# Spreading the first tile's expert selection over the last sixteen pairs of a fused transformer block

## The chip, the cores and the metric

The kernel runs on one core of one Trainium2 chip. The metric is the device time of one execution in microseconds, here the median of three runs: 599.81 us (599.3 to 600.5). One further execution was taken with the hardware profiler. Its core span is 598.2 us and its own time 600.0 us, so 1.8 us lie around the span.

The engines are called TensorE (PE; its weight loads are PEld), VectorE (DVE), ScalarE (ACT), GpSimd (POOL) and SyncE (SP, which issues the DMAs). Each works through its own list of instructions in order, and waits on semaphores where it needs another engine.

## The reference

Eight images are cut into patches, embedded and joined with 128 text tokens: 8 x 192 tokens of 256 features. Then comes one block of causal attention (16 heads of 64, two null keys, distance bias), and one feed-forward block that adds a dense part and a part from 1024 small experts:

```python
h = jnp.concatenate([tokens_of_patches, txt], axis=1)            # 8 x 192 x 256
h = h + attention(layernorm(h))                                   # 16 heads, out @ Wout
x = layernorm(h)
q = (x @ W_q.T).reshape(b, t, 2, 4, 64)                           # 4 retrieval heads, 2 halves
sim = jnp.einsum('pbthn,hkpn->pbthk', q, keys)                    # 64 keys in each half
scores_xy, idx_xy = jax.lax.top_k(sim, 8)
all_scores = scores_xy[0][..., :, None] + scores_xy[1][..., None, :]   # 8 x 8 candidates
scores, pk = jax.lax.top_k(all_scores.reshape(b, t, h, 64), 8)
w = silu(jnp.einsum('btd,bthkd->bthk', x, down_embed[indices]) * softmax(scores))
h = h + silu(x @ W_up.T) @ W_down.T + jnp.einsum('bthk,bthkd->btd', w, up_embed[indices])
```

## The kernel before

The 1536 tokens are 12 tiles of 128. Three stages follow one another.

**The start** (up to about 63 us) loads, embeds and normalises all tiles.

**The pair loop** is written out for 32 steps k = 0 to 31, numbered `pair(k, ...)` on each engine. A group is three tiles, or two images; a pair is two heads; k counts the 8 pairs of each of the 4 groups. One step does parts of several pairs at once, so that the chain within a pair is spread: TensorE projects the queries and keys of k + 4 (`project_qk`), transposes the probabilities of k (`probs_T`, two halves b = 0, 1), projects the values of k + 1 (`project_v`), transposes the queries and keys of k + 3 (`qk_T`), makes the scores of k + 2 (`scores`) and applies the probabilities of k (`values`). VectorE takes bias and row minima of k + 1 (`row_min`), divides its probabilities by their sums (`row_factor`, `divide`), scales k + 3 (`qk_scale`), copies the transposed probabilities of k (`probs_copy`) and sums squares (`qk_norms`). ScalarE takes exponentials (`exps`) and empties PSUM banks. GpSimd makes inverse norms and the bias (`inv_norms`, `pair_bias`). In the last steps the parts for k + 4, k + 3 and so on fall away, as no later pair is left: from k = 28 on there is no `project_qk`, from 29 on no `qk_T`.

**The tiles.** Then every tile goes through the output projection (`out_projection`, 8 matmuls), the norm of the second block (`ffn_hid`, `ffn_stats`, `ffn_mean`, `ffn_norm`), a transpose (`f_T`), the key scores (`key_scores`), the selection on VectorE (`key_tops`, `candidates`, `key_indices`, `best_pairs`, `without_best`, `chosen_pairs`, `chosen_rows`, `pair_counts`, `key_distances`, `ranks`), the probabilities on GpSimd (`probabilities`, `counts`), the dots with all experts (`expert_dots`, `gates`, `silu`, `weights`) and the dense and expert outputs. `step(t, ...)` handles tile t and starts tiles t + 1 and t + 2. What tiles 0 and 1 need before `step(0)` is put into the last four steps of the pair loop, by the argument `tile` (0 to 3 for k = 28 to 31): the output projections of tiles 0 and 1 in k = 28 and 29, `f_T` and `key_scores` of tile 0 in k = 29, its tops, indices and best pairs in k = 30, the rest of its selection and `expert_dots` in k = 31, and there also the key scores of tile 1. `step(-1)` and `step(0)` on TensorE then begin with `dense_up(0)` (two halves) and the output projection of tile 2.

The order on each engine is the order in the code; nothing reorders it. Only the waits decide when an instruction runs.

Of the kernel before, what the change touches and what calls it, by code (L numbers as in the profile page):

```python
# [11 lines left out]
P = 128  # L12
TILES = B * N // P
GROUPS = 4
# [24 lines left out]
def build_program(nc, patches, txt, vec, tokW, rows, Wq, Wkv, null_k, null_v, Wout, WupT, WdownT, Wr, keysT,  # L39
# [7 lines left out]
    with ctx:  # L47
# [41 lines left out]
        sim = sb("sim", [P, 2, 2, RH, NKEY])  # L89

# [4 lines left out]
        def early(*shape):  # L95
# [7 lines left out]
            elif len(shape) == 3:  # L103
# [17 lines left out]
        Wq_sb = tmp("Wq_sb", [P, DC, INNER])  # L121
        Wkv_sb = tmp("Wkv_sb", [P, DC, 2 * INNER])
        dist = tmp("dist", [QB, SC])
        slope = tmp("slope", [QB, HEADS])
        aT_all = tmp("aT_all", [P, DC, TILES * P])
        xnT_all = tmp("xnT_all", [P, DC, TILES * P])
# [20 lines left out]
        act = tmp("act", [P, 2, FC, P])  # L147
        pxy = tmp("pxy", [P, RH, EX, NKEY])
        wT = tmp("wT", [P, EC, P])
        top = tmp("top", [P, 2, RH, TOPK])  # L150
        tix = tmp("tix", [P, 2, RH, TOPK], u32)
        tixf = tmp("tixf", [P, RH, TOPK])
        tiy = tmp("tiy", [P, RH, TOPK], fp16)
        cand = tmp("cand", [P, RH, TOPK, TOPK])
        cand2 = tmp("cand2", [P, RH, TOPK, TOPK])
        best = tmp("best", [P, RH, TOPK])
        chosen = tmp("chosen", [P, RH, TOPK, TOPK])
        count = tmp("count", [P, RH, TOPK])
        epx = tmp("epx", [P, 2, RH * (EX + NKEY + TOPK * TOPK + TOPK)])
        ntop = tmp("ntop", [P, 2, RH])  # L160
        nbest = tmp("nbest", [P, RH])
# [3 lines left out]
        over = tmp("over", [P, RH, TOPK])  # L165
        chov = tmp("chov", [P, RH, TOPK, TOPK])
        ohx = tmp("ohx", [P, RH, EX, TOPK])
        dif = tmp("dif", [P, RH, NKEY, TOPK], fp16)
        nr = tmp("nr", [P, RH, NKEY + EX], fp16)
# [39 lines left out]
                      "f_tix", "f_cnt", "f_ohx", "f_rz", "f_dl", "f_over", "f_mean"))  # L209

# [80 lines left out]
        def _(pool):  # L291
# [130 lines left out]
            def negatives(t):  # L422
                wait_alone(pool, f_sel, t * SEL_LEN + SEL_TOP, "pool")
                nc.gpsimd.tensor_scalar(ntop[:], top[:, :, :, 0:1].rearrange("p a h k -> p a (h k)"), -1.0, None,
                                        ALU.mult).then_inc(f_arg, 1)
                wait_alone(pool, f_sel, t * SEL_LEN + SEL_BEST, "pool")
                nc.gpsimd.tensor_scalar(nbest[:], best[:, :, 0:1].rearrange("p h k -> p (h k)"), -1.0, None,
                                        ALU.mult).then_inc(f_arg, 1)

            def pair(k, s, m1, m2, norms):  # L430
# [10 lines left out]
                null_values(k + 1, m1, 1 - s)  # L441

# [11 lines left out]
            def group(n0, g, last):  # L454
                for m in range(PAIRS - 1 if last else PAIRS):
# [4 lines left out]
                    if last and PAIRS - 4 <= m < PAIRS - 2:  # L460
                        ffn_norm(m - (PAIRS - 4))
                        pool.wait_ge(f_rstd, 3 * (m - (PAIRS - 4)) + 3)
# [4 lines left out]
            negatives(0)  # L467

            def probabilities(t, h):
                pool.wait_ge(f_exp, EXPS * t + 2 * h + 2)  # L470
                if not isinstance(t, int) or t > 0:
                    pool.wait_ge(f_sil, 4 * t + h - 3)
                e = epx[:, t % 2 if isinstance(t, int) else prob_slot[0], :]
                nc.gpsimd.tensor_tensor(  # L474
                    pxy[:, h], e[:, h * EX:(h + 1) * EX].unsqueeze(2).broadcast_to([P, EX, NKEY]),
                    e[:, RH * EX + h * NKEY:RH * EX + (h + 1) * NKEY].unsqueeze(1).broadcast_to([P, EX, NKEY]),
                    ALU.mult).then_inc(f_px, 1)
# [12 lines left out]
            def counts(t):  # L490
                wait_alone(pool, f_tix, 2 * t + 1, "pool")
                nc.gpsimd.tensor_scalar(over[:], tixf[:], float(EX), None, ALU.is_ge).then_inc(f_over, 1)
                pool.wait_ge(f_ohx, 3 * t + 1)
                pool.wait_ge(f_cnt, t + 1)
                nc.gpsimd.tensor_tensor(ohx[:], ohx[:], count[:].unsqueeze(2).broadcast_to([P, RH, EX, TOPK]),
                                        ALU.mult).then_inc(f_ohx, 1)
                pool.wait_ge(f_over, t + 1)
                if not isinstance(t, int) or t > 0:
                    pool.wait_ge(f_last, t)
                nc.gpsimd.tensor_tensor(chov[:], chosen[:], over[:].unsqueeze(3).broadcast_to([P, RH, TOPK, TOPK]),  # L500
                                        ALU.mult).then_inc(f_ohx, 1)

            prob_slot = [0]

            def step(t, slot, a, b, c, d):
                prob_slot[0] = 1 - slot
                first = isinstance(t, int) and t == 0
                if first:
                    ffn_norm(2)
# [21 lines left out]
        def _(dve):  # L531
# [148 lines left out]
            def key_tops(t, slot):  # L680
                wait_alone(dve, f_sim, t + 1, "dve")
                for p in range(2):
                    for h in range(RH):
                        nc.vector.max(top[:, p, h, :], sim[:, slot, p, h, :]).then_inc(f_sel, 1)
# [7 lines left out]
            def key_indices(t, slot):  # L692
                for p in range(2):
                    for h in range(RH):
                        nc.vector.max_index(tix[:, p, h, :], top[:, p, h, :], sim[:, slot, p, h, :]).then_inc(f_sel, 1)
# [6 lines left out]
            def without_best(t):  # L702
                after(t, SEL_BEST)
                for h in range(RH):
# [29 lines left out]
            def ranks(t):  # L734
# [932 lines left out]
```

## Time and profile before

| | |
|---|---|
| median of three runs | 599.81 us |
| profiled execution, own time | 600.0 us |
| its span | 598.2 us |
| PE busy | 569.2 us (95%) |
| DVE busy | 524.4 us (88%) |
| ACT busy | 460.0 us (77%) |
| POOL busy | 444.0 us (74%) |
| chain that ended last | PE 82%, DVE 6%, ACT 5%, issue 2%, POOL 2% |

In the table the busy share is the time in which an engine had an instruction under way, over the whole span; it is a mean over stages with different limits. The chain that ended last is followed back from the last instruction, at each step to what released it; an engine's share in it is the time in which it alone held the end back.

### The profile page before, as it was taken

How to read it: one execution, taken by the hardware profiler on the slowest of the kernel's cores; microseconds unless marked ns; L12 is line 12 of the kernel's file. 1: busy time of each engine (PE TensorE's matmuls, PEld its weight loads, DVE VectorE, ACT ScalarE, POOL GpSimd, SP SyncE). 2: the span in 40 equal slices, each digit the busy share in tenths (PEclk: the TensorE clock that was granted, in tenths of full speed). 3: DMA queues.
4: the chain of work that ended last, by engine and by line, in shares of the span. 5: the costliest groups of instructions: out<-in, count | busy, mean ns of one | idle time of the engine just before them, and what ended most of it. 6: DMA issues, size and time to landing. Idle time of an engine off the chain costs nothing.

```text
span 598.2 us, 13626 instructions
## 1 busy us (share of the span) xinstructions
PE 569.2 (95%) x4273; PEld 472.4 (79%) x4273; DVE 524.4 (88%) x1725; ACT 460.0 (77%) x1384; POOL 444.0 (74%) x510
## 2 busy tenths in 40 slices
PE   4898999999999999999989879999999999999987
PEld 3787899999999999999876457777777777777776
DVE  4978788889888988888877999999999999999992
ACT  2687999998999999999777855866866866866942
POOL 6677577766787666877627579788798798798891
PEclk9998999999999999999998899999999999999999
DMA  8930000000000000000001110110100102000000
GB/s 270 376 148 0 2 3 2 1 3 2 2 3 1 2 3 2 2 1 3 1 2 72 35 36 1 36 36 0 35 26 9 35 16 80 0 9 11 0 10 18
DMA packets 14459, 19.33 MB, mean 32 GB/s; under 512 B 1458, under 2 KB 12226, under 8 KB 13636
## 3 DMA queue, kind: packets, MB, share of 16 engines
q1 hardware_dynamic: 14404, 18.64, 9.2%
q8 instruction: 29, 0.48, 0.3%
q14 instruction: 26, 0.21, 0.1%
HBM read 12.87 MB, written 1.57 MB: 24 GB/s over the span
## 4 chain that ended last, share of the span: by engine, by line
PE 82%; DVE 6%; ACT 5%; issue 2%; POOL 2%; DMA 1%; SPq 0%; DVEq 0%; ACTq 0%; POOLq 0%
PE psum L1285 15%; PE psum L1513 7%; PE psum L1295 7%; PE psum L1376 6%; PE psum L1357 6%; PE psum L1507 6%; PE psum L1306 6%; PE psum L1329 6%; PE psum L1487 5%; PE psum L1316 5%; PE psum L1370 3%; PE psum L1341 3%; PE psum L1494 3%; PE psum L1241 2%; PE psum L1501 1%
## 5 line engine op out<-in xcount | busy, mean ns | idle before, releaser
L474 POOL TENSOR_TENSOR pxy<-epx 128x1024 f32<-128x1024 f32 x48 | 91.4, 1925 | 2.8 <-ACT epx L1013 2.8
L488 POOL TENSOR_TENSOR wh<-wh 128x1024 f32<-128x1024 f32 x34 | 80.4, 2364 | 2.3 <-DVE wh L862 1.4
L375 POOL TENSOR_TENSOR pbias<-dist,slope 96x292 f32<-96x292 f32 x64 | 75.9, 1186 | 7.7 <-DVE rowmin L638 3.0
L360 POOL TENSOR_TENSOR rn<-rn,half 128x12 f32<-128x12 f32 x32 | 73.5, 2297 | 2.7
L1285 PE MATMUL psum<-Wq_sb,xnT_all 128*128 128x128 f32 x384 | 62.4, 286 | 1.4 <-ACT xnT_all L1094 1.1
L862 DVE SCALAR_TENSOR_TENSOR wh<-psum,gsil 128x1024 f32<-128x1024 f32 x48 | 58.2, 1215 | 4.7 <-ACT gsil L1160 2.9
L1285 PE MATMUL psum<-Wkv_sb,aT_all 128*128 128x128 f32 x384 | 59.4, 278 | 0.0
L965 ACT ACTIVATE up_sb<-up_sb,rowmin 96x98 f32<-96x98 f32 (+1 forms) x128 | 51.7, 407 | 5.2 <-DVE rowmin L638 5.2
L965 ACT ACTIVATE S<-S,rowmin 96x98 f32<-96x98 f32 (+1 forms) x128 | 51.7, 407 | 5.0 <-DVE rowmin L638 5.0
L1285 PEld LDWEIGHTS psum<-Wq_sb,xnT_all 128*128 128x128 f32 x384 | 51.3, 194 | 5.2 <-issue 1.7
L847 DVE TENSOR_TENSOR pxy<-psum,pxy 128x2048 f32<-128x2048 f32 x24 | 53.8, 2280 | 0.0
L1160 ACT ACTIVATE gsil<-pxy,rz 128x1024 f32<-128x1024 f32 x48 | 51.5, 1143 | 2.4 <-DVE pxy L847 2.4
L1285 PEld LDWEIGHTS psum<-Wkv_sb,aT_all 128*128 128x128 f32 x384 | 51.5, 195 | 0.0
L358 POOL TENSOR_SCALAR rn<-ss 128x12 f32<-128x12 f32 x32 | 8.0, 249 | 57.4 <-DVE ss L623 55.8
L1487 PEld LDWEIGHTS psum<-fT,Wup_sb 128*128 128x128 f32 x384 | 45.4, 193 | 6.1 <-issue 5.8
L1295 PE MATMUL psum<-Wkv_sb,aTv 128*128 128x128 f32 x384 | 49.0, 277 | 0.6 <-ACT xnT_all L1094 0.6
L1295 PEld LDWEIGHTS psum<-Wkv_sb,aTv 128*128 128x128 f32 x384 | 45.4, 192 | 0.8 <-issue 0.8
L1487 PE MATMUL psum<-fT,Wup_sb 128*128 128x128 f32 x384 | 45.3, 276 | 0.0
L1376 PE MATMUL psum<-down_sb,fT 128*128 128x512 f32 x96 | 45.0, 613 | 0.1
L1507 PE MATMUL psum<-Wdn_sb,act 128*128 128x256 f32 x192 | 44.0, 379 | 0.5 <-ACT act L1155 0.5
L1513 PE MATMUL psum<-up_sb,wT 128*128 128x256 f32 x176 | 41.0, 385 | 1.1 <-ACT wT L1174 1.1
L1507 PEld LDWEIGHTS psum<-Wdn_sb,act 128*128 128x128 f32 x192 | 36.3, 190 | 6.9 <-ACT act L1155 0.6
(165 smaller groups left out, 1556.1 us busy)
## 6 DMA issues: line engine op xcount, KB each, us to landing
oTs<-oT SPq DMA_DIRECT2D x8, 512.0 KB, 3.5
Wkv_sb<-Wkv SPq DMA_DIRECT2D x2, 1024.0 KB, 11.1
oT<-patches SPq DMA_DIRECT2D x4, 384.0 KB, 5.6
out<-hid SPq DMA_DIRECT2D x12, 128.0 KB, 1.7
Wq_sb<-Wq SPq DMA_DIRECT2D x1, 1024.0 KB, 8.4
Wout_sb<-Wout SPq DMA_DIRECT2D x1, 1024.0 KB, 12.9
Wup_sb<-WupT SPq DMA_DIRECT2D x1, 1024.0 KB, 14.7
down_sb<-downT SPq DMA_DIRECT2D x1, 1024.0 KB, 16.1
```

The lines of the kernel that those rows point to most:

```text
L360: nc.gpsimd.tensor_tensor(rn[:], rn[:], half[:, 0:4 * TPG], ALU.pow).then_inc(a_rn, 1)
L375: nc.gpsimd.tensor_tensor(pbias[:, hh, :], dist[:], slope[:, bass.ds(m * 2 + hh, 1)].broadcast_to([QB, SC]), ALU.mult).then_inc(a_bias, 1)
L474: nc.gpsimd.tensor_tensor(pxy[:, h], e[:, h * EX:(h + 1) * EX].unsqueeze(2).broadcast_to([P, EX, NKEY]), e[:, RH * EX + h * NKEY:RH * EX + ...
L488: nc.gpsimd.tensor_tensor(wh[:, into, :], wh[:, into, :], wh[:, other, :], ALU.add).then_inc(f_sum, 1)
L862: nc.vector.scalar_tensor_tensor(out=wh[:, h, :], in0=psum[:, at * 512:at * 512 + EXPERTS], scalar=0.0, in1=gsil[:, h].rearrange("p x y -> ...
L965: nc.scalar.activation(S[s][:, b, hh, lo:lo + cnt], S[s][:, b, hh, lo:lo + cnt], ACT.Exp, bias=rowmin[:, b, hh, q:q + 1], scale=-1.0, accu ...
L1285: last = mm(bank[t // 2][:, ((t % 2) * 2 + j) * P:((t % 2) * 2 + j + 1) * P], lhs[:, c, g * TOK + t * P:g * TOK + (t + 1) * P], w[:, c, m ...
L1295: last = mm(bank[2][:, t * P:(t + 1) * P], aTv[:, c, t * P:(t + 1) * P], Wkv_sb[:, c, m * P + INNER:(m + 1) * P + INNER], start=(c == 0), ...
L1376: last = mm(bank[2 + k][:], fT[:, slot, c, :], down_sb[:, c, k * 512:(k + 1) * 512], start=(c == 0), stop=(c == DC - 1))
L1487: last = mm(bank[4 + k][:, j * P:(j + 1) * P], Wup_sb[:, c, f * P:(f + 1) * P], fT[:, slot, c, :], start=(c == 0), stop=(c == DC - 1))
L1507: mm(bank[home][:, 0:DIM], act[:, slot, k, :], Wdn_sb[:, k, :], start=(k == 0), stop=False)
L1513: last = mm(bank[home][:, 0:DIM], lhs[:, e, :], up_sb[:, e, :], start=False, stop=(e == EC - 1))
```

## The change

The first tile's output projection moves from k = 28 to k = 16, its norm statistics to k = 17, its transpose to k = 20, its key scores to k = 21; its selection is cut into pieces that stand behind `row_min` (`behind_minima`) or before `probs_copy` (`before_copies`) in k = 22 to 26, and behind the copies or before them in k = 28 and 29. The output projection of the second tile moves from k = 29 to k = 24, its transpose and key scores from k = 30 and 31 to k = 29. In the moved steps PSUM bank 2, the home of the values' projection, takes the results, so `project_v` waits there until they are read. On ScalarE the exponentials for the selection move to k = 28 and 29; on GpSimd the negated tops to k = 26, the counts and the first two probabilities to k = 29, the other two to k = 30. The tiles that the selection writes get memory of their own, as they now live beside the pair loop's. The core of the diff:

```diff
+        LAST = GROUPS * PAIRS - 1
+        HID, STATS, TRANS, SCORES = (16, 24), (17, 25), 20, 21
...
+                    if k == LAST - 5:
+                        negatives(0)
+                    if k == LAST - 2:
+                        counts(0)
+                        probabilities(0, 0)
+                        probabilities(0, 1)
+                        pool.wait_ge(f_px, 2)
+                    if k == LAST - 1:
+                        probabilities(0, 2)
+                        probabilities(0, 3)
...
+            def behind_minima(k):
+                if k in STATS:
+                    ffn_stats(STATS.index(k))
+                if k == 22:
+                    key_tops(0, 0, range(0, 4))
+                if k == 23:
+                    candidates(0)
+                if k == 26:
+                    without_best(0, range(0, 2))
+
+            def before_copies(k):
+                if k == 22:
+                    key_tops(0, 0, range(4, 8))
+                if k == 23:
+                    key_indices(0, 0, range(0, 2))
+                if k == 24:
+                    key_indices(0, 0, range(2, 8))
+                if k in HID:
+                    ffn_hid(HID.index(k), 2)
+                if k in STATS:
+                    ffn_mean(STATS.index(k))
+                if k == 25:
+                    best_pairs(0)
+                if k == 26:
+                    without_best(0, range(2, 4))
+                if k == 28:
+                    chosen_pairs(0)
+                if k == 29:
+                    pair_counts(0)
+
+            def behind_copies(k):
+                if k == 28:
+                    chosen_rows(0)
+                if k == 29:
+                    key_distances(0)
+                    rank_keys(0)
...
-                if tile in (2, 3):
+                if k == LAST - 1:
                     probs_copy(k, 0)
-                if tile == 2:
                     row_factor(k + 1, 0)
-                    key_tops(0, 0)
-                    candidates(0)
+                    rank_rows(0)
                     row_factor(k + 1, 1)
                     probs_copy(k, 1)
-                    key_indices(0, 0)
-                    best_pairs(0)
-                    without_best(0)
-                    return
-                if tile == 3:
-                    chosen_pairs(0)
-                    chosen_rows(0)
-                    probs_copy(k, 1)
-                    pair_counts(0)
-                    key_distances(0)
-                    ranks(0)
                     softmax_sum(0)
                     return
+                if k == LAST:
+                    probs_copy(k, 0)
+                    key_tops(1, 1)
+                    probs_copy(k, 1)
+                    return
...
+                if k == 28:
+                    indices(0)
                 if c1:
                     exps(k + 1, 1, 1 - s)
...
+                if k in HID or k in (TRANS, SCORES):
+                    pe.wait_ge(a_V, 4 * k + 4)
+                if k in HID:
+                    out_projection(HID.index(k), 2)
+                if k == TRANS:
+                    f_T(0, 2)
+                if k == SCORES:
+                    key_scores(0, 0, 2)
...
-                if tile == 0:
-                    pe.wait_ge(a_qT, k + 3)
-                    pe.wait_ge(a_kT, k + 3)
-                    out_projection(0, 0)
-                if tile == 1:
-                    pe.wait_ge(a_qT, PAIRS * GROUPS)
+                if k == 29:
                     pe.wait_ge(a_kT, PAIRS * GROUPS)
-                    out_projection(1, 1)
-                if tile == 1:
-                    f_T(0, 0)
+                    f_T(1, 1)
```

TensorE at the border of k = 27 and k = 28, before: the last `values`, then the output projection of tile 0 (`Wout_sb`), then `probs_T` (from `ident,S`).

```order
L1329 MATMUL psum<-up_sb,V 64x192 [waits a_pT]
L1329 MATMUL psum<-up_sb,V 64x192
L1329 MATMUL psum<-up_sb,V 64x96 x2
L1357 MATMUL psum<-Wout_sb,oT 128x256 [waits ld_out,a_kT,a_qT]
L1357 MATMUL psum<-Wout_sb,oT 128x256 x7
L1316 MATMUL psum<-ident,S 98x96 [waits a_nm,a_min]
```

The same border in the changed kernel.

```order
L1380 MATMUL psum<-up_sb,V 64x192 [waits a_pT]
L1380 MATMUL psum<-up_sb,V 64x192
L1380 MATMUL psum<-up_sb,V 64x96 x2
L1367 MATMUL psum<-ident,S 98x96 [waits a_nm,a_min]
L1367 MATMUL psum<-ident,S 98x96
```

The eight matmuls are gone from here, and `probs_T`, which waits for the row minima (`a_min`), follows at once. They now stand at the start of k = 16, between `values` and `project_qk`:

```order
L1380 MATMUL psum<-up_sb,V 64x96 x2
L1408 MATMUL psum<-Wout_sb,oT 128x256 [waits ld_out,a_V]
L1408 MATMUL psum<-Wout_sb,oT 128x256 x7
L1336 MATMUL psum<-Wq_sb,xnT_all 128x128 [waits a_kT,a_qT]
L1336 MATMUL psum<-Wq_sb,xnT_all 128x128
```

VectorE from the last copy of k = 29 to the end of k = 31 in the changed kernel (`ISA` is the row minimum, `dif` and `nr` the distances and ranks of the selection, `pTs` and `up_sb` the copied probabilities); rows that only continue the minimum are left out.

```order
L662 COPY up_sb<-psum 98x576
L746 TENSOR_TENSOR dif<-ioy,tiy 128x2048
L752 TENSOR_REDUCE nr<-dif 128x4x64
L654 ISA up_sb,rowmin<-psum,pbias 96x98
...
L662 COPY pTs<-psum 98x576
L667 RECIPROCAL rrec<-rowsum 96x4
L757 TENSOR_REDUCE nr<-ohx 128x4x16
L667 RECIPROCAL rrec<-rowsum 96x4
L662 COPY up_sb<-psum 98x576
L729 RECIPROCAL rz<-zs 128x4
```

Before, the row minimum of pair 31 followed that copy directly, and `dif` and `nr` stood behind the last copy of k = 31.

```order
L646 COPY up_sb<-psum 98x576
L638 ISA up_sb,rowmin<-psum,pbias 96x98
...
L646 COPY up_sb<-psum 98x576
L727 TENSOR_REDUCE count<-chosen 128x32
L730 TENSOR_TENSOR dif<-ioy,tiy 128x2048
L736 TENSOR_REDUCE nr<-dif 128x4x64
L739 TENSOR_REDUCE nr<-ohx 128x4x16
L713 RECIPROCAL rz<-zs 128x4
```

The two long instructions of the selection have moved ahead of a row minimum of the attention.

## Rows read from the trace of the kernel before

**Rows 1.** Windows: busy us of each engine, PE clock granted, DMA.

```profile
279.20:287.40 8.20, 8.20 (x88) 7.58 (x86) 7.22 (x31) 7.46 (x27) 5.89 (x8) 1.00 0.01 2
312.00:320.20 8.20, 7.06 (x30) 3.47 (x28) 5.49 (x32) 8.08 (x35) 3.58 (x3) 0.79 0.01 2
336.60:344.80 8.20, 5.79 (x22) 3.56 (x22) 8.20 (x11) 6.39 (x25) 7.68 (x6) 0.79 0.00 0
```

**Rows 2.** Chain that ended last: start us, us, what; TensorE in the loop.

```profile
280.50 2.88 PE psum L1285 x24
...
288.70 3.65 PE psum L1357 x16
...
297.85 3.65 PE psum L1357 x16
301.50 0.22 PE psum L1363 x2
...
304.08 1.75 PE psum L1370 x4
```

**Rows 3.** Waits, 195 to 350 us: engine, line, waited for: us, times, longest.

```profile
DVE pTs L646 <- PE psum L1316: 6.4, 12, 0.8
```

**Rows 4.** Timeline of VectorE in k = 28: start us, us, instruction, idle before it.

```profile
289.62 0.17 DVE L651 RECIPROCAL rrec<-rowsum 96x4 f32<-96x4 f32 x1 [0.40 <-ACT up_sb L965]
...
290.65 0.95 DVE L629 TENSOR_TENSOR qk<-qk,rn 128x768 f32<-128x768 f32 x1
...
294.05 0.17 DVE L651 RECIPROCAL rrec<-rowsum 96x4 f32<-96x4 f32 x1
...
295.08 0.75 DVE L646 COPY up_sb<-psum 98x576 f32<-98x576 f32 x1
```

**Rows 5.** Chain, VectorE in the first step of the tiles.

```profile
330.52 1.02 DVE top L684 x8
331.54 0.33 DVE hid L665
...
334.00 1.56 DVE tix L695 x8
```

**Rows 6.** Timeline of VectorE, selection of tiles 0 and 1.

```profile
316.16 0.41 DVE L717 TENSOR_TENSOR chosen<-cand 128x256 f32<-128x256 f32 x1
318.36 0.95 DVE L721 TENSOR_TENSOR ohx<-iox,tixf 128x512 f32<-128x512 f32 x1 [1.78 <-ACT tiy L1030]
...
321.54 1.21 DVE L730 TENSOR_TENSOR dif<-ioy,tiy 128x2048 f16<-128x2048 f16 x1
322.79 2.29 DVE L736 TENSOR_REDUCE nr<-dif 128x256 f16<-128x2048 f16 x1
...
341.85 2.28 DVE L730 TENSOR_TENSOR dif<-ioy,tiy 128x2048 f16<-128x2048 f16 x1
```

**Rows 7.** Chain through k = 30 and 31.

```profile
306.68 0.26 DVE up_sb L638
...
307.26 1.71 ACT up_sb L965 x8
...
313.00 1.35 ACT up_sb L974 x4
...
314.84 5.16 PE psum L1376 x8
320.00 0.51 PE psum L1316 x6
...
320.54 0.76 DVE up_sb L646
```

**Rows 8.** Timeline of TensorE: start of k = 30, behind k = 31.

```profile
308.66 0.70 PE L1316 MATMUL psum<-ident,S 96*98 96x96 f32 x6 [0.52 <-DVE rowmin L638]
...
323.81 3.73 PE L1487 MATMUL psum<-fT,Wup_sb 128*128 128x128 f32 x32
...
327.61 3.67 PE L1357 MATMUL psum<-Wout_sb,oT 128*128 128x256 f32 x16
```

More of the change, by code:

```diff
@@ L507, in step @@
                 first = isinstance(t, int) and t == 0
+                if b and not c:
+                    return
                 if first:
@@ L690, in candidates, with key_indices @@
                     top[:, 1].unsqueeze(2).broadcast_to([P, RH, TOPK, TOPK]), ALU.add).then_inc(f_sel, 1)
[L692 to L695, printed above, removed]
+            def key_indices(t, slot, part=range(2 * RH)):
+                for i in part:
+                    p, h = divmod(i, RH)
+                    nc.vector.max_index(tix[:, p, h, :], top[:, p, h, :], sim[:, slot, p, h, :]).then_inc(f_sel, 1)
             def best_pairs(t):
@@ L700, in best_pairs, with without_best @@
                     nc.vector.max(best[:, h, :], cand[:, h].rearrange("p a b -> p (a b)")).then_inc(f_sel, 1)
-            def without_best(t):
+            def without_best(t, part=range(RH)):
                 after(t, SEL_BEST)
-                for h in range(RH):
+                for h in part:
                     nc.vector.match_replace(out=cand2[:, h].rearrange("p a b -> p (a b)"), in_to_replace=best[:, h, :],
@@ L770, in pair @@
                     qk_scale(k + 3, 1 - s)
-                if tile in (0, 1):
-                    ffn_hid(tile, tile)
-                    ffn_stats(tile)
-                    ffn_mean(tile)
+                before_copies(k)
                 probs_copy(k, 0)
@@ L836, in group @@
                     c1, c3, c4 = (not last or m < PAIRS - k for k in (1, 3, 4))
-                    pair(g * PAIRS + m, m % 2, c1, c3, c4, tile=m - (PAIRS - 4) if m >= PAIRS - 4 and last else None)
+                    pair(g * PAIRS + m, m % 2, c1, c3, c4)
             for g in range(GROUPS - 1):
@@ L906, in step @@
                 first = isinstance(t, int) and t == 0
-                if b:
+                if b and not first:
                     key_tops(t + 1, other)
@@ L1145, in group @@
                     c1, c2, c3, c4 = (not last or m < PAIRS - k for k in range(1, 5))
-                    pair(g * PAIRS + m, g, m, m % 2, c1, c2, c3, c4,
-                         tile=m - (PAIRS - 4) if m >= PAIRS - 4 and last else None)
+                    pair(g * PAIRS + m, g, m, m % 2, c1, c2, c3, c4)
             for g in range(GROUPS - 1):
@@ L1410, in pair @@
                         pe.wait_ge(g_slotv, 2 * (g + 2))
+                    if k in HID:
+                        pe.wait_ge(f_hid, HID.index(k) + 1)
+                    if k == TRANS:
+                        pe.wait_ge(f_fT, 1)
+                    if k == SCORES:
+                        pe.wait_ge(f_sim, 1)
                     project_v(k + 1, m1)
-                if tile == 3:
+                if k == LAST:
                     pe.wait_ge(a_V, 4 * PAIRS * GROUPS)
@@ L1432, in pair @@
                 values(k, 1, s)
-                if tile == 3:
+                if k == 29:
                     key_scores(1, 1, 1)
```

151 lines of the change are left out of this document (76 added, 75 removed).

## The prediction

> **What bounds the kernel now.** I read the windows first. In a window of one pair, 279.2 to 287.4 us, TensorE is busy for all 8.20 us at a granted clock of 1.00, VectorE for 7.22, ScalarE for 7.46 and GpSimd for 5.89 [rows 1]. So up to k = 27 the pair loop goes at the pace of TensorE, and whatever work is put on TensorE there is paid in full. In 312 to 320.2 us, which is k = 30 and 31, TensorE is busy for 7.06 us only, with a clock of 0.79 on the mean, and ScalarE for 8.08: there the waits between the engines rule. In 336.6 to 344.8 us, the first step of the tiles, VectorE is busy for all 8.20 us and TensorE for 5.79 [rows 1]: that step goes at the pace of VectorE.
>
> Second, the chain of waits. In k = 27 it goes through TensorE with 2.88 us of `project_qk` (24 matmuls). In k = 28 and 29 there is no such projection, and in its place stand the output projections of tiles 0 and 1, 3.65 us each, then the 0.22 us transpose and the 1.75 us key scores of tile 0 [rows 2]. This is what the reader is to see: a pair without a projection has 8.20 - 2.88 = 5.32 us of work on TensorE, and a round of VectorE and ScalarE does not go that fast. The output projections fill a hole.
>
> **The change part by part.** I count from the end of `values` of k = 27, 288.70 us in the trace [rows 2], as zero.
>
> *What TensorE gets earlier.* Before k = 28 it now does two output projections, one transpose and one key score: 3.65 + 3.65 + 0.22 + 1.75 = 9.27 us [rows 2]. As it has no idle time there [rows 1], zero comes 9.27 us later. No matmul is added or removed; the same 9.27 us are missing behind zero, and the question is how much of them comes back.
>
> *What VectorE gets earlier.* In k = 16 to 26 it has two sorts of idle time in each pair: 0.40 us for the exponentials, ahead of the reciprocal [rows 4], and 6.4 us in 12 waits, 0.53 each, for the transposed probabilities [rows 3]. The pieces stand at just these two places. The eight tops of k = 22 take 1.02 us in two halves [rows 5], against 0.93. Six of the eight index searches in k = 24 take 6/8 x 1.56 = 1.17 us and `ffn_hid` 0.33 [rows 5], in a pair that TensorE itself makes 3.65 longer. What is 0.1 late in one pair is taken up by the 0.53 of the next. I cost all this at nothing. If that cover were gone, each piece would be exposed: the tops 1.02, the rest of this kind about 2, so 3 us in all. The GpSimd and ScalarE pieces in these pairs stand beside 2.3 and 0.7 us of idle time in each pair [rows 1] and are costed at nothing too; the key scores and the projections that others wait for make TensorE's own pair longer by at least as much.
>
> *The pairs from k = 28 on.* I follow VectorE's queue, which has the most work there. Its first reciprocal of k = 28 starts at 0.92 (289.62 us). From one such start to the next instruction a division takes 1.03, the scaling 0.9, a copy 0.7 [rows 4]. Now `chosen_pairs`, 0.41, stands ahead of the first copy, and `chosen_rows`, 0.95, behind the second [rows 6]. So the row minimum of pair 30 starts at 0.92 + 1.03 + 0.9 + 0.41 + 0.7 + 1.03 + 0.7 + 0.95 = 6.6. ScalarE starts its exponentials 0.58 us behind the first minimum (306.68 to 307.26) and needs 1.71 [rows 7], so the division of k = 29 starts at 6.6 + 2.3 = 8.9. TensorE has waited by then: it is released 1.98 us behind the first minimum (306.68 [rows 7], 308.66 [rows 8]), at 8.6. It was through with k = 28 at about 7.4: VectorE's last copy of k = 28 ends at 5.7, and half the scores and `values` follow.
>
> In k = 29 follow a division 1.03, `pair_counts` 0.4 (as long as `chosen_pairs`), a copy 0.7, a division 1.03, a copy 0.7, the distances 1.21 and their minima 2.29 [rows 4, 6]: 8.9 + 7.4 = 16.3. Only now comes the row minimum of pair 31. Before, it started at 306.68 - 288.70 = 18.0 [rows 7]. So of 9.27 us taken away from TensorE only 1.7 us are won here. The 3.5 us of distances and minima stand right in the chain, ahead of the minimum for which ScalarE and TensorE both wait.
>
> From that minimum to `expert_dots` it was 314.84 - 306.68 = 8.16 us, over exponentials, the values' copy and `last_divide` (1.35) on ScalarE [rows 7]. The chain is the same afterwards, with ScalarE's norm of tile 1 gone and a copy of the key scores added; I take 7.8, so `expert_dots` starts at 24.1. Its eight 512-column matmuls took 5.16 us (314.84 to 320.00) [rows 7], where four of the same size took 1.75 [rows 2], so eight at full clock 3.5; the clock of 0.79 in that window [rows 1] is the difference. As TensorE now idles more in k = 28 to 30, I keep 5.16; the bounds are 3.5, and 7.0 with all of it at 1.2 GHz. It ends at 29.3. Behind it the last transposes, the copy of 0.76, `values` and the output copy need some 2.6 us, without the key scores that stood there too (320.00 to 323.81 with 1.75 of them [rows 2, 7, 8]). TensorE starts `dense_up` at 31.9, before at 323.81 - 288.70 = 35.1 [rows 8]. The sum: 9.27 + 31.9 - 35.1 = 6.1 us later.
>
> *The first step of the tiles.* VectorE has less to do at the end of the loop: distances, minima and tops of tile 1 are done. But its next work, `ffn_hid` of tile 2, waits for the output projection of tile 2, and that stands on TensorE behind `dense_up`: 327.61 + 3.67 = 331.28 us [rows 8], against the 331.54 at which VectorE came to it [rows 5]. So VectorE was 0.3 us late at this place, and that is all that its lighter load brings. From there on it works without idle time as before [rows 1], with the same instructions. GpSimd's probabilities of tile 0, done earlier, are waited for by nobody but `gates`, which lie ahead of that point.
>
> 6.1 - 0.3 = 5.8 us on the span. The profiled execution had 600.0 us, of which 1.8 are around the span; the median of the runs is 0.2 lower. 599.8 + 5.8 = 605.6, and with my sums rounded up in two places I say 605.5.
>
> **A rule weighed against the trace.** The distances read two arrays in SBUF. They took 1.21 us for tile 0 and 2.28 for tile 1 [rows 6]. In the changed kernel GpSimd does its counts and probabilities just when they run, so 2.28 is the upper end and 1.21 the lower; I take the lower, as for tile 0 GpSimd was working on the counts as well. The Trainium skill ("SBUF — State Buffer", section "SBUF: two separate sides") says that VectorE with two SBUF operands and GpSimd share one pair of ports as an exclusive lock, and the one that comes second waits for the whole instruction of the other. By that rule the distances would come 1.1 us later wherever GpSimd's product has started first; by the row of tile 0 nothing would.
>
> **The rivals.**
> - *The distances wait for GpSimd.* 2.28 - 1.21 = 1.07 us in the chain, 606.6. For it: the row of tile 1. Against it: that of tile 0.
> - *The clock.* If TensorE is at full speed in `expert_dots`, 5.16 - 3.5 = 1.7 less, 603.9; if it is at 1.2 GHz all through, 1.8 more, 607.4, and a little more for the transposes around it. The more idle time in k = 28 to 30 speaks for the second.
> - *The pieces do not fit into the waits of k = 16 to 26.* Up to 3 us, 608.5. Against it: 7.22 of 8.20 us busy.
> - *Faster: the last four pairs close up.* TensorE has about 21 us of work left there: 35.1 less 9.27 less the idle time and the low clock, some 5. If VectorE and ScalarE worked side by side without waiting on each other, `dense_up` would start at some 21 to 22, which is 9.27 + 21.5 - 35.1 = -4.3 us: 595.5. From 25.8 down the kernel is faster; the row minimum of pair 31 would have to start at 10, not at 16.3. For it: VectorE loses all of its selection from k = 30 and 31. Against it: the sum above, in which four divisions (4.1), four copies (2.8) and one minimum (2.0) make up 8.9 of the 16.3 us, before the first reciprocal, the exponentials and the selection are counted.
> - *No difference.* The same with half of that gain; nothing makes it stop just there.
>
> **How the numbers follow.** The forecast has a chance of 0.5, with a range of its own of 603.5 to 607.5. The wait for GpSimd 0.15, the clock one way or the other 0.1, the pieces that do not fit 0.07. All of these are slower: 0.82. The last pairs close up: 0.12. No difference, by which I mean within 0.2%, or 1.2 us, about what this kernel's measurement can tell: 0.06. The range goes from 600.5, half-way into the gain, to 609.0, where both bounds on distances and clock and a part of the pieces come together.
>
> **What would show it.** In the profile of the changed kernel: TensorE without idle time up to k = 27, whose `values` end at 298.0 us. Then waits of TensorE for row minima and copies in k = 28 to 30, some 1 to 2 us each, and a granted clock under 1 there. The row minimum of pair 31 at 314.3, `expert_dots` from 322 to 327.3, `dense_up` from 329.9, and VectorE idle for 2 to 4 us ahead of `ffn_hid` of tile 2, which starts at 337.3. From there on the same distances as before. The prediction is wrong if the row minimum of pair 31 starts under 310 us, if VectorE stops TensorE ahead of k = 28, or if the first step of the tiles is shorter than before by more than 1 us.

## The result and the profile after

The changed kernel takes 606.52 us, the median of five runs (603.04 to 607.67), against 599.81 us for the kernel before in the same session: 1.0105 times as long, 95% interval 1.0076 to 1.0134. The forecast was 605.5 us. The profiled execution has its own time of 607.67 us and a span of 605.9 us, 7.7 more than before; of the five runs it is the longest. The five runs lie on two levels that go with TensorE's mean granted clock over the whole execution: 603.04 and 604.18 us at 0.991 and 0.992, 606.52 to 607.67 us at 0.986 to 0.989. The kernel before has the same split, smaller: in its 21 executions measured beside "changed, run again" of the table below, 596.17 to 599.73 us at 0.994 and 599.78 to 600.92 us at 0.991. Lower clock against lower clock the kernels are some 7 us apart, higher against higher some 5. The account below is of profiled executions of the lower clock (0.989 after, 0.991 before).

As in the prediction, zero is the end of `values` of k = 27, which is 0.66 us behind the start of its last eight matmuls: 288.70 us before, 297.98 after.

The windows, with the columns of [rows 1] (length; busy us of PE, PEld, DVE, ACT, POOL; PE clock; DMA share; GB/s). The second one covers the same microseconds as the second of [rows 1]; the last is a stretch of the first step of the tiles:

```profile
287.70:295.90 8.20, 8.20 (x92) 7.58 (x90) 7.22 (x31) 7.72 (x27) 5.97 (x8) 1.00 0.00 0
312.00:320.20 8.20, 6.39 (x31) 3.76 (x32) 7.00 (x21) 2.85 (x14) 4.81 (x3) 0.58 0.01 3
345.00:353.20 8.20, 6.06 (x24) 3.81 (x25) 7.95 (x9) 5.59 (x21) 7.79 (x6) 0.79 0.00 0
```

The reader is to see that a pair of the loop is as full on TensorE as it was, while in 312 to 320.2 us TensorE is now slowed twice: 1.81 us of idle time (before 1.14), and a granted clock of 0.58 (before 0.79). The two windows hold different work, as the changed kernel is 9.3 us later there.

The chain that ended last, from k = 28 to the first step (start us, us, what):

```profile
304.83 0.27 DVE S L654
305.14 1.72 ACT S L1015 x8
306.88 0.18 DVE rrec L667
307.09 1.50 DVE S L675 x4
...
309.70 3.39 DVE S L675 x4
313.09 0.68 DVE up_sb L662
313.81 1.29 PE psum L1357 x8
315.10 2.12 PE psum L1380 x16
317.22 2.96 PE psum L1421 x4
320.19 0.50 PE psum L1367 x6
...
325.28 3.46 PE psum L1427 x8
...
335.47 3.52 PE psum L1408 x16
339.02 0.43 DVE hid L681
```

In [rows 2] this chain was TensorE alone up to k = 29. Now it runs over VectorE and ScalarE from k = 28 on: minima, exponentials, reciprocal, division, copy, and only then matmuls. The entry of 3.39 us, a division (`S` by `rrec`, L675), is the largest one of VectorE and ScalarE, and the prediction had it at about 0.9 (1.03 with the reciprocal).

TensorE in k = 28 to 30, the timeline, with the idle time before an instruction and its releaser in brackets:

```profile
298.55 0.70 PE L1367 MATMUL psum<-ident,S 96*98 96x96 f32 x6 [0.57 <-DVE rowmin L654]
...
301.99 0.70 PE L1367 MATMUL psum<-ident,S 96*98 96x96 f32 x6 [1.37 <-DVE pTs L662]
...
309.63 0.70 PE L1367 MATMUL psum<-ident,up_sb 96*98 96x96 f32 x6 [1.03 <-DVE pTs L662]
...
313.81 1.29 PE L1357 MATMUL psum<-kT,qT 64*96 64x98 f32 x8 [2.80 <-DVE up_sb L662]
...
317.15 3.03 PE L1421 MATMUL psum<-simW,fT 128*128 128x512 f32 x4
...
325.12 3.63 PE L1427 MATMUL psum<-down_sb,fT 128*128 128x512 f32 x8
```

These are the holes that the moved work left: 0.57, 1.37, 1.03 and 2.80 us. Behind the last one the four matmuls of `key_scores` take 2.96 us of the chain, where four of the same size took 1.75 in [rows 2], and `expert_dots` takes 3.46 us, where [rows 7] had 5.16. (The timeline counts each group some 0.1 us longer than the chain: 3.03 and 3.63.)

Three points divide each kernel's time: the first copy to `oT` in the pair loop, zero, and the first of the two long multiplications in `gates` of the first step of the tiles (in the kernel before 68.61, 288.70 and 350.03 us). From there to the end of the span it is 248.2 us before and 248.3 after. Ahead of the first point nothing differs between the kernels, yet it lay anywhere from 67.0 to 69.1 us in the ten profiled executions, so I leave that part out. The differences that are left agree with those of the medians within 1.3 us:

| kernel | median us | ratio to before, with interval | first copy to zero | zero to `gates` | both, against before |
|---|---|---|---|---|---|
| before | 599.81 | | 220.1 | 61.3 | |
| changed | 606.52 | 1.0105 (1.0076 to 1.0134) | 228.9 | 59.6 | +7.1 |
| changed, run again | 607.18 | 1.0128 (1.0111 to 1.0145) | 228.9 | 59.4 | +6.9 |
| distances late | 609.30 | 1.0180 (1.0144 to 1.0216) | 228.9 | 62.2 | +9.7 |
| products late | 606.22 | 1.0139 (1.0102 to 1.0176) | 228.9 | 58.6 | +6.1 |
| both late | 605.18 | 1.0084 (1.0044 to 1.0125) | 228.9 | 58.5 | +6.0 |
| one projection early | 601.85 | 1.0041 (1.0017 to 1.0065) | 223.5 | 59.8 | +1.9 |
| third projection in k = 28 | 607.92 | 1.0156 (1.0116 to 1.0196) | 228.9 | 61.0 | +8.5 |
| holes filled | 600.40 | 1.0018 (1.0007 to 1.0029) | 225.7 | 56.7 | +1.0 |
| before, counts first | 599.79 | 1.0004 (0.9994 to 1.0014) | 220.1 | 61.2 | -0.1 |

(In the last row `gates` are counted back from the end of their second half, which waits there. The kernel before had medians of 598.89 us when measured beside "distances late", "products late", "one projection" and "third projection", and 599.57 beside the other four. Each ratio is to the executions of the kernel before measured beside that kernel.)

So the change puts 8.8 us into the loop and takes 1.7 us out of what follows, in the profiled executions.

### The profile page after: what moved, and what is told of

The parts are those of the page before. It is cut to its first block, busy times and chain, and to the rows that moved or that the text cites. A ratio compares the mean times of both kernels' runs of the same rounds, so it can differ in the third digit from the quotient of the medians.

```text
span 605.9 us, 13633 instructions
## 1 busy us (share of the span) xinstructions
PE 571.3 (94%) x4273; PEld 473.6 (78%) x4273; DVE 525.6 (87%) x1725; ACT 459.9 (76%) x1384; POOL 448.1 (74%) x510
## 4 chain that ended last, share of the span: by engine, by line
PE 80%; DVE 8%; ACT 6%; issue 2%; POOL 1%; DMA 1%; SPq 0%; DVEq 0%; ACTq 0%; POOLq 0%
PE psum L1336 14%; PE psum L1564 7%; PE psum L1408 6%; PE psum L1538 6%; PE psum L1346 6%; PE psum L1558 6%; PE psum L1427 6%; PE psum L1380 5%; PE psum L1357 5%; PE psum L1367 4%; PE psum L1421 4%; PE psum L1392 3%; PE psum L1545 3%; PE psum L1292 2%; PE psum L1552 1%
## 5 line engine op out<-in xcount | busy, mean ns | idle before, releaser
L454 POOL TENSOR_TENSOR pxy<-epx 128x1024 f32<-128x1024 f32 x48 | 93.5, 1969 | 1.0 <-ACT epx L1063 0.9
L362 POOL TENSOR_SCALAR rn<-ss 128x12 f32<-128x12 f32 x32 | 8.0, 251 | 62.8 <-DVE ss L639 61.2
L1357 PE MATMUL psum<-kT,qT 64*96 64x98 f32 (+1 forms) x512 | 40.7, 297 | 2.9 <-DVE up_sb L662 2.8
L1427 PE MATMUL psum<-down_sb,fT 128*128 128x512 f32 x96 | 43.3, 593 | 0.1
L662 DVE COPY pTs<-psum 98x576 f32<-98x576 f32 x32 | 24.2, 756 | 21.5 <-PE psum L1367 21.3
```

Source lines behind the costliest of these rows:

```text
L454: nc.gpsimd.tensor_tensor(pxy[:, h], e[:, h * EX:(h + 1) * EX].unsqueeze(2).broadcast_to([P, EX, NKEY]), e[:, RH * EX + h * NKEY:RH * EX + ...
L1357: last = mm(bank[3 + 2 * b + hh][0:QB, at:at + cnt], qT[lo:lo + DH, s, b * N + q * QB:b * N + (q + 1) * QB], kT[lo:lo + DH, s, b, 0:cnt], ...
L1427: last = mm(bank[2 + k][:], fT[:, slot, c, :], down_sb[:, c, k * 512:(k + 1) * 512], start=(c == 0), stop=(c == DC - 1))
```

## The experiments

**Distances late.** The prediction blamed the distances and their minima for the late row minimum of pair 31. This kernel moves both from k = 29 to behind the last copy of k = 30.

```diff
             def behind_copies(k):
-                if k == 29:
-                    key_distances(0)
-                    rank_keys(0)
...
                     probs_copy(k, 1)
+                    key_distances(0)
+                    rank_keys(0)
                     softmax_sum(0)
```

> The changed kernel with the distances and their minima of tile 0 moved from the end of k = 29 to behind the last copy of k = 30. Theory A (they stand in the chain ahead of the row minimum of pair 31): that minimum starts 3.4 us earlier after the end of k = 27 (17.1, minus the 1.21 and 2.29, with the stretched division left as it is: about 15.7 instead of 19.1), and the time falls by about 3.4 us, to 603. Theory B (TensorE's own work and its low clock set the last pairs): 606.5, no change.

Measured: 609.30 us (608.68 to 610.20), slower than the changed kernel, which neither theory expected. The two engines in k = 29, timeline of VectorE:

```profile
309.42 5.07 DVE L675 TENSOR_SCALAR S<-S,rrec 96x98 f32<-96x98 f32 x4
314.42 0.74 DVE L662 COPY up_sb<-psum 98x576 f32<-98x576 f32 x1
```

and of GpSimd:

```profile
310.60 3.77 POOL L454 TENSOR_TENSOR pxy<-epx 128x1024 f32<-128x1024 f32 x2
```

and the chain there:

```profile
309.42 1.41 DVE S L675 x3
310.83 1.68 issue
312.51 1.98 DVE S L675
314.49 0.68 DVE up_sb L662
```

The last of the division's four instructions takes 1.98 us and comes to its end at 314.49 us, when both of GpSimd's products are through (310.60 + 3.77 = 314.37). The same place in the changed kernel:

```profile
309.70 3.39 DVE L675 TENSOR_SCALAR S<-S,rrec 96x98 f32<-96x98 f32 x4
313.01 0.74 DVE L662 COPY up_sb<-psum 98x576 f32<-98x576 f32 x1
313.68 1.21 DVE L746 TENSOR_TENSOR dif<-ioy,tiy 128x2048 f16<-128x2048 f16 x1
```

and GpSimd's row there:

```profile
310.88 5.77 POOL L454 TENSOR_TENSOR pxy<-epx 128x1024 f32<-128x1024 f32 x2
```

and the last two of the division's four instructions by themselves:

```profile
310.96 1.90 DVE L675 TENSOR_SCALAR S<-S,rrec 96x98 f32<-96x98 f32 x1
312.78 0.31 DVE L675 TENSOR_SCALAR S<-S,rrec 96x194 f32<-96x194 f32 x1
```

The third starts 0.08 us behind the first product (310.88) and takes 1.90 us, as long as that product (1.91 us, from 310.88 to 312.79). The fourth gets through in 0.31 us between the two products, and the second product then takes 3.89 us. Its end, 316.7 us, is 1.8 us behind the end of the distances, 314.89, which is about one product's length. In "distances late" the third starts 0.08 us behind the first product as well, and yet the fourth waits for the second product. So an instruction of the division can be held for a whole product, and the second product was held for some 2 us, until the distances were through or nearly so. What decided which one went first at the end of the first product is not shown: it went one way in the three profiles with the distances behind the division (the changed kernel's two and that of "third projection in k = 28") and the other way in the single one without. The distances themselves start only at 313.68 us, 0.9 us after the fourth instruction did.

The row minimum of pair 31 came 17.4 us behind zero, 1.7 earlier than the 19.1 of the changed kernel, but TensorE had then waited 4.48 us for a copy and ran the key scores at a low clock (3.78 us), with pair 30's transposes queued behind them at 322.12 us. Theory A had the minimum at 15.7.

**Products late.** GpSimd's first two products (`probabilities(0, 0)` and `(0, 1)`) go from k = 29 to k = 30; the distances stay.

```diff
                         counts(0)
+                        pool.wait_ge(f_ohx, 3)
+                    if k == LAST - 1:
                         probabilities(0, 0)
                         probabilities(0, 1)
                         pool.wait_ge(f_px, 2)
-                    if k == LAST - 1:
                         probabilities(0, 2)
```

> The changed kernel with GpSimd's first two probability products of tile 0 moved from k = 29 to k = 30. Theory A (the second division of k = 29 on VectorE, 3.39 us for four instructions, is held up by GpSimd's products beside it): it takes 1.0 to 1.3 us, the row minimum of pair 31 starts 2.1 to 2.4 us earlier, the time falls by 2, to about 604.3. Theory B (the division waits for something else, say ScalarE's accumulator): it stays at 3.4 us and the time at 606.5.

Measured: 606.22 us (605.76 to 607.48). VectorE in k = 29:

```profile
308.75 1.74 DVE L676 TENSOR_SCALAR S<-S,rrec 96x98 f32<-96x98 f32 x4
...
311.09 1.20 DVE L747 TENSOR_TENSOR dif<-ioy,tiy 128x2048 f16<-128x2048 f16 x1
```

With the products gone the second division takes 1.74 us and not 3.39, so the products make up 1.65 us of it. The rest above the 0.91 us of [rows 4] falls beside GpSimd's counts; in "holes filled", where GpSimd is through with them (307.10 us), the same division takes 0.91:

```profile
307.26 0.91 DVE L679 TENSOR_SCALAR S<-S,rrec 96x98 f32<-96x98 f32 x4
```

The row minimum of pair 31 starts at 314.53, 17.5 us behind zero, 1.6 earlier. `expert_dots` comes 1.0 earlier (26.1 against 27.1), and `gates` 1.0 as well (58.6 against 59.6). The other 0.6 went to the key scores, 3.5 us at a low clock. The distances took 1.20 us, as beside the products: nothing held them in either kernel. Theory A was right on the division's cause, but not on the time: it had 2 us less, and the median is no different from the changed kernel's within the intervals.

**Both late.** Both moves together, to see what the last pairs give when VectorE's queue in k = 29 is free.

> The changed kernel with both moves: the distances behind the last copy of k = 30, and GpSimd's first two products in k = 30. Theory A (VectorE's queue alone decides): the row minimum of pair 31 starts at 14.1 us after the end of k = 27 and expert_dots 3.4 us earlier than with the products late alone, 602.8. Theory B (TensorE's queue decides as well: the key scores of tile 1, at the low clock, stand ahead of the transposes of k = 30): the minimum starts at 14.1, but the transposes not before 21, expert_dots as with the products late alone, 606.2.

Measured: 605.18 us (601.12 to 606.96). The chain:

```profile
312.29 2.12 PE psum L1380 x16
314.40 3.48 PE psum L1421 x4
317.88 0.50 PE psum L1367 x6
```

and the timeline of VectorE:

```profile
310.87 0.24 DVE L655 CUSTOM_DVE_ANT_0 up_sb<-psum,pbias 96x98 f32<-96x98 f32 x1
...
318.41 0.76 DVE L663 COPY pTs<-psum 98x576 f32<-98x576 f32 x1 [5.05 <-PE psum L1367]
```

The row minimum of pair 31 starts 14.1 us behind zero, 5.0 earlier than in the changed kernel, and `gates` start only 1.1 earlier. VectorE gives the 5 us back in one wait of 5.05: TensorE has its own queue of scores, `values` and the slow key scores ahead of pair 30's transposes. So two limits lie one behind the other, and freeing the first uncovers the second. This is theory B. The median is 0.3% under that of the changed kernel measured beside it, less than the intervals tell apart. Its six runs have the two levels too: 601.12 and 601.66 us at a mean clock of 0.994, 604.92 to 606.96 us at 0.986 to 0.989.

**One projection early.** The kernel before, with only the output projection of tile 0 and its `ffn_hid` moved from k = 28 to k = 16. It asks what one moved piece costs without any selection.

```diff
+                if k == 16:
+                    pe.wait_ge(a_V, 4 * k + 4)
+                    out_projection(0, 2)
...
-                if tile == 0:
-                    pe.wait_ge(a_qT, k + 3)
-                    pe.wait_ge(a_kT, k + 3)
-                    out_projection(0, 0)
```

> The kernel before with one part of the change alone: the output projection of tile 0 and its addition in k = 16 instead of k = 28; the selection stays where it was. Theory A (paid in full in the saturated pairs, partly regained in k = 28, which then goes at VectorE's pace): k = 27 ends 3.65 us later, k = 28 takes 7.6 instead of 9.15 us, the time is 2.1 us longer, 601.9. Theory B (the hole closes by itself, k = 28 shrinks to TensorE's 5.5 us): no difference, 599.8.

Measured: 601.85 us (597.90 to 603.11), +0.41%. The loop is 3.4 us longer for matmuls of 3.65. The timeline of TensorE in k = 28:

```profile
291.56 0.70 PE L1319 MATMUL psum<-ident,S 96*98 96x96 f32 x6 [0.58 <-DVE rowmin L638]
...
295.14 0.70 PE L1319 MATMUL psum<-ident,S 96*98 96x96 f32 x6 [1.51 <-DVE pTs L646]
...
298.74 3.72 PE L1360 MATMUL psum<-Wout_sb,oT 128*128 128x256 f32 x16
```

From zero (290.98) to the next projection it is 7.8 us, where it was 9.15 with the projection inside [rows 2]: 1.3 of 3.65 us came back, and most of the other 2.3 is in the waits of 0.58 and 1.51 us. The time is the 601.9 of theory A. This is the change in small. `expert_dots` happened to take 3.46 us here and not 5.16, which brought `dense_up` another 1.3 us forward; the first step gave most of that back, with more waiting for GpSimd's products, so that from zero to `gates` only 1.6 us are left.

**Third projection in k = 28.** The changed kernel with the output projection of tile 2 and its `ffn_hid` in the first hole, and no longer behind `dense_up`.

```diff
+                if k == 28:
+                    pe.wait_ge(a_qT, k + 3)
+                    pe.wait_ge(a_kT, k + 3)
+                    out_projection(2, 0)
```

> The changed kernel with the output projection of tile 2 and its addition put into the hole in k = 28 that the change has left, out of the first step of the tiles. Theory A (TensorE has idle time in k = 28, and the first step waits for this projection): k = 28 gets some 1 us longer, the 3.07 us wait of VectorE ahead of the addition goes, the time falls by about 2, to 604.5. Theory B (the first step is bound by ScalarE's silu or by VectorE's gates): 1 us longer, 607.5.

Measured: 607.92 us (606.80 to 609.08). The projection filled TensorE's idle time in k = 28, and its wait in k = 29 for pair 29's copy was as long as in the changed kernel. The timeline of TensorE:

```profile
306.40 0.44 PE L1414 MATMUL psum<-ident,fn 128*128 128x128 f32 x2
...
314.27 0.74 PE L1357 MATMUL psum<-kT,qT 64*96 64x98 f32 x8 [2.80 <-DVE up_sb L662]
...
325.36 1.03 PE L1427 MATMUL psum<-down_sb,fT 128*128 128x512 f32 x1
```

k = 28 ends 1.0 us later against zero than in the changed kernel. `expert_dots` took 5.16 us here and not 3.46: this time it lay in a stretch of low clock (0.66 from 325 to 330 us). The wait of 3.07 us ahead of `ffn_hid` of tile 2 is gone, yet from `dense_up` to `gates` it is 25.1 us, only 1.1 less than the 26.2 of the changed kernel, because VectorE now waits elsewhere in the step, longest for ScalarE's indices. The time is that of theory B, but `expert_dots` alone is 1.7 us longer by the clock, more than the 1.4 us by which this kernel is behind the changed one in the table:

```profile
347.93 0.69 DVE L737 TENSOR_TENSOR ohx<-iox,tixf 128x512 f32<-128x512 f32 x1 [2.57 <-ACT tiy L1080]
```

**The changed kernel again.** Its first five runs lay between 603.04 and 607.67 us, so it ran once more.

> The changed kernel itself once more, on the chip and in the rounds of the three others of this call. Its five runs so far lay between 603.0 and 607.7 us. Theory A (the last pairs and the loop are the same in each execution and the start before the pair loop varies): the time from the first output copy of the pair loop to the end of k = 27 is again 228.8 us, and from there to the second gates 59.7; median 605 to 607. Theory B (TensorE's clock in the last pairs varies): the second interval differs by 1 to 3 us.

Measured: 607.18 us (607.10 to 607.30). The profile repeats the first one: the loop 228.9 us, `gates` 59.4 behind zero. All four runs have a mean clock of 0.986 to 0.989; the shorter time of the higher clock did not come up.

**Holes filled.** Work that is due anyway stands in the holes: the selection of tile 0 stays spread, the output projection of tile 1 stands in k = 28 and that of tile 2 in k = 29, with tile 1's norm, transpose and key scores in k = 28 to 31, and distances and products late. The tops of tile 1 go back to the first step. Several things differ at once from the changed kernel, so the gain is that of the whole arrangement.

```diff
-        HID, STATS, TRANS, SCORES = (16, 24), (17, 25), 20, 21
+        HID, STATS, TRANS, SCORES = (16, 28), (17,), 20, 21
...
                     pe.wait_ge(a_qT, PAIRS * GROUPS)
...
-                    f_T(1, 1)
+                    out_projection(2, 1)
```

> The selection of tile 0 spread as in the changed kernel, but the output projection of tile 1 in k = 28 and that of tile 2 in k = 29, tile 1's norm, transpose and key scores as in the kernel before, and distances and products late. Work moved ahead of k = 28 is 3.65 + 0.22 + 1.75 = 5.6 us instead of 9.3. Theory A (what counts is whether TensorE's holes in k = 28 and 29 hold work that must be done anyway): dense_up starts 31 to 32 us after the end of k = 27, 37 in before's coordinates against 35.1; with the shorter first step about 599 to 600. Theory B (the spread selection costs on its own): it stays at 604 to 606.

Measured: 600.40 us (599.81 to 601.21), 1.1% less than the changed kernel measured beside it, and 0.18% above the kernel before. The chain:

```profile
292.71 3.65 PE psum L1413 x16
...
302.20 3.65 PE psum L1413 x16
...
317.38 3.46 PE psum L1432 x8
...
324.81 3.58 PE psum L1547 x32
```

TensorE is the chain through k = 28 and most of k = 29 again, as in [rows 2], and its matmuls keep full speed there: the granted clock from 306 to 316 us is 1.00, in the changed kernel 0.82. The moved work is 5.62 us here and the loop is 5.6 us longer; of these 4.6 come back behind zero. This is theory A, with `dense_up` 31.9 us behind zero.

**Before, counts first.** The kernel before, with GpSimd's counts of tile 1 ahead of its first two products in the first step, to see whether the distances of 2.28 us [rows 6] cost anything there.

```diff
-                if b:
+                if b and not first:
                     probabilities(t + 1, 0)
                     probabilities(t + 1, 1)
...
                 if b:
                     counts(t + 1)
+                if b and first:
+                    probabilities(t + 1, 0)
+                    probabilities(t + 1, 1)
```

> The kernel before with one thing exchanged on GpSimd in the first step of the tiles: the counts of tile 1 ahead of its first two products. Theory A (VectorE's three instructions with two SBUF operands there, 0.87, 2.38 and 2.28 us against 0.41, 0.68 and 1.21 alone, wait for GpSimd's products, and that step goes at VectorE's pace): up to 3.2 us less from the addition of tile 2 to the second gates, 18.5 before, 15.5 then; 596. Theory B (the products only move, and then run beside the distances or are waited for by the gates): within 1 us of 598.9.

Measured: 599.79 us (598.85 to 600.71), no difference. VectorE's rows:

```profile
338.51 2.28 DVE L733 TENSOR_TENSOR dif<-ioy,tiy 128x2048 f16<-128x2048 f16 x1
...
351.06 2.29 DVE L850 TENSOR_TENSOR pxy<-psum,pxy 128x2048 f32<-128x2048 f32 x1 [1.58 <-POOL pxy L474]
```

The distances are as long beside the counts, and the second half of `gates` waits for the products that came later. The time is that of theory B. But the contention that theory A names is there: `chosen_pairs` and `chosen_rows` of tile 1 took 0.41 and 0.69 us here, in the kernel before 0.87 and 2.38. VectorE reached `gates` 1.8 us earlier, and gave nearly all of it back in the wait of 1.58.

## Why the prediction was right, and where it was not

**The loop pays, nearly in full.** Predicted 9.27 us; the loop became 8.8 us longer, and TensorE shows no wait in the trace up to k = 27. The missing 0.5 us I have not traced: with the pieces of tile 0 alone in the loop (holes filled) 5.62 us showed up as 5.6, while one projection of 3.65 (one projection early) showed up as 3.4.

**The pieces hide in k = 16 to 26.** Right. All kernels with the whole selection in the loop have the same 228.9 us, and VectorE never held TensorE there.

**Pair 30.** Row minimum 6.6 us behind zero, measured 304.57 - 297.98 = 6.6. Division of k = 29 at 8.9, measured 8.9 (306.88). That the first is met so well is in part luck: the second division of k = 28 took 1.33 us and not 0.91, and `chosen_rows` 0.60 us (303.97 to 304.57) and not 0.95. TensorE waited 0.19 us ahead of k = 29 and not the 1.2 that lie between the 7.4 and 8.6 of the prediction.

**Pair 31.** Predicted 16.3, measured 317.12 - 297.98 = 19.1. This is the step that failed: the two divisions of k = 29, put at 1.03 each. From the reciprocal to what follows, the first took 1.71 us (306.88 to 308.59) and the second 3.51 (309.58 to 313.09): 5.22 us where 2.06 were reckoned. That is 3.2 us too much, of an error of 2.8. [Rows 4] showed two divisions of k = 28 at 0.91 us each, though beside the first GpSimd had long instructions too (2.30 us from 287.88, 1.87 from 290.26). The next division of the same trace, the first of k = 29, was already longer, and the prediction did not read it:

```profile
298.93 1.50 DVE L659 TENSOR_SCALAR S<-S,rrec 96x98 f32<-96x98 f32 x4
```

So the 0.7 us too much in the first division do not come from the change. That they come from GpSimd's `pair_bias`, which runs beside it in both kernels, is likely and not shown. Of the 2.5 us too much in the second, 1.65 go with the products, by the experiment without them (1.74 us); the rest falls beside the counts. I weighed the contention only for the distances, which in fact took their 1.21 us. The Trainium skill ("SBUF — State Buffer", section "SBUF: two separate sides") words it so that a VectorE instruction in a 2-port mode stands under the same exclusive lock as one with two SBUF inputs, and whoever starts first keeps it for the whole instruction. By that rule, if the divisions run in such a mode, one that meets a product of 1.9 us can take as long as the product; the 1.90 and 1.98 us pieces agree. Applied to the second division, one product would have added 1.9 of the 2.8 us that are missing, by an estimate. That it is one product and not two, as in "distances late", it would not have told.

**From there to `expert_dots`.** Predicted 7.8 us, measured 325.12 - 317.12 = 8.0.

**The clock.** `expert_dots` was kept at 5.16 us and took 3.5. The slow stretch exists, and deeper than before (0.58 against 0.79), but it lay earlier and hit the key scores, 1.2 us longer than in [rows 2]. So the rival on the clock, full speed in `expert_dots`, came true for that term. Its 1.7 us have the other sign than the 2.8 us of pair 31, and that the two cancel is luck; in "third projection in k = 28" `expert_dots` took 5.16 us. So `dense_up` started 33.4 us behind zero where 31.9 was predicted, off by only 1.5.

**The first step.** `ffn_hid` of tile 2 waited 3.07 us, predicted 2 to 4:

```profile
339.02 0.42 DVE L681 TENSOR_TENSOR hid<-hid,psum 128x256 f32<-128x256 f32 x1 [3.07 <-PE psum L1408]
```

It lies 41.0 us behind zero, before 42.8 (331.54 [rows 5]), predicted 39.3; from there to `gates` it is 18.6 us, before 18.5. So from there on the step is as long as it was, as predicted.

**The sum.** Predicted +5.8 us of span; by the terms measured it is 8.8 - 1.7 = 7.1, and 0.6 more in this execution from its start and its end. Too much was paid back on paper: 3.5 us were to come back and 1.7 did. The loop's cost, 0.5 too high, made up for a part. Without the 1.7 us of the clock the forecast would have been short by nearly 3 us.

**The rivals.** "The distances wait" did not happen as told, its mechanism did, at another instruction. "The pieces do not fit" is ruled out: the loop grew by 8.8 us, less than TensorE's moved work alone, and TensorE waits for nothing in it. "No difference" is ruled out by the interval, 1.0076 to 1.0134. "The last pairs close up" needed the row minimum of pair 31 at 10 us behind zero; even with distances and products moved out of k = 29 it was 14.1, and then TensorE's queue took over.

## What to carry to other kernels

Work moved out of a late stretch into one where an engine is full is paid there nearly in full (8.8 of 9.27 us), and comes back only as far as the chain through the late stretch gets shorter. Here that chain became VectorE's, and the work taken away had been filling what are holes of TensorE without it: of the first projection's 3.65 us only 1.3 came back in k = 28. Before moving filler, ask what the engine will do instead, and whether other due work can take the place, as in the kernel with the holes filled, which got back 4.6 of 5.6 us. When work of GpSimd is put beside VectorE, go through all of VectorE's instructions there for such as GpSimd may hold up, and reckon with up to a whole instruction of GpSimd for a meeting, not a share of it; read first in the trace before which of them are already longer than their like.

## What I had not expected of the hardware

- Four small divisions of 0.91 us in all took 1.50 us beside GpSimd's `pair_bias`, 1.74 beside its counts, and 3.39 or 5.07 beside counts and 1.9 us products. Taking work away from VectorE behind the division made the division longer, though it started just as far ahead of the products (1.18 us in both); by what means is not shown.
- The granted clock was low behind idle time of TensorE, but how long the waits are does not settle it. Behind waits of 1.03 and 2.80 us, `scores` took 1.29 us for eight matmuls (the eight before them 0.74), and the key scores 3.03 us where the timeline of the kernel before has 1.91. In every kernel with these holes the key scores took 2.80 to 3.78 us, also in "products late", where no wait in k = 28 and 29 was over 1.38 us. In the kernel before `expert_dots` took 5.16 us behind waits of 0.58, 0.40 and 0.16 us, and in "one projection early" 3.46 behind practically the same. With the holes filled the clock was 1.00 from 306 to 316 us, where the changed kernel has 0.82 and the kernel before 0.95; its mean over the whole span is the changed kernel's, 0.989, as low stretches came later, in the first step.
